# Four projections of the local attention moved between the last pieces of the grouped-head attention, and the input's shift moved to GpSimd

## The diff under test

The first four projections are issued by TensorE after the steps n = 14 and 15, at the head of step 16 and after step 17, where they stood after steps 16, 17, 18 and 19. ScalarE empties the first one after step 15, the next one between `rows` and `keep` of step 16, and the third at the end of step 16; the fourth comes behind step 17 as before. The sixth projection goes ahead of `group_tokens(3)`. GpSimd makes the four copies of the shift, one after the other, once its four sums and the products of the group's values are done; VectorE makes them no more in this place.

```diff
--- before.py
+++ after.py
@@ -241,6 +241,7 @@
         rt_full = sem("norms_turned")
         rt_rdy = sem("norms_copied")
         shift_rdy = sem("shifted")
+        half_shifted = sem("half_shifted")
         on_rdy = sem("heads_copied")
         q_apart = [sem("query_heads_apart_scalar"), sem("query_heads_apart_vector")]
         a_val = sem("group_values_ready")
@@ -509,6 +510,15 @@
                                     continue
                                 pool.tensor_tensor(dst, pc[:, j % 2, :], ps_[:, j % 2, :],
                                                    ALU.add).then_inc(sum_rdy, 1)
+                        if br < 0:
+                            pool.wait_ge(a_val, 1)
+                            pool.wait_ge(sum_rdy, 4)
+                            for c in range(CHUNKS):
+                                pool.tensor_copy(hT[0:64, cc(c)],
+                                                 xT[0:64, 1 + c * CH:1 + (c + 1) * CH]).then_inc(half_shifted, 1)
+                                pool.wait_ge(half_shifted, c + 1)
+                                pool.tensor_copy(hT[64:128, cc(c)], xT[64:128, c * CH:(c + 1) * CH]).then_inc(shift_rdy, 1)
+                                pool.wait_ge(shift_rdy, c + 1)
                         for t in range(TILES if br >= 0 else 0):
                             n = on(br, t)
                             pool.wait_ge(win_rec, n + 1)
@@ -630,19 +640,22 @@
                         for n in range(A_PIECES + 4):
                             if n % 2 == 0 and n + 2 < A_PIECES:
                                 group_scores(n + 2, 2)
+                            if n == 16:
+                                first_queries(2)
                             if 4 <= n:
                                 group_weigh(n - 4)
                             if 2 <= n < A_PIECES + 2:
                                 group_turn(n - 2)
                             if n >= 8 and n % 4 == 0:
                                 group_tokens((n - 8) // 4)
+                            if n in (14, 15, 17):
+                                first_queries({14: 0, 15: 1, 17: 3}[n])
                             if n >= 11 and n % 4 == 3 and n < A_PIECES:
                                 group_back((n - 11) // 4)
-                            if n >= A_PIECES:
-                                first_queries(n - A_PIECES)
                         first_queries(4)
+                        first_queries(5)
                         group_tokens(3)
-                        for k in range(5, B_QK):
+                        for k in range(6, B_QK):
                             first_queries(k)
                         group_back(2)
                         pe.wait_ge(shift_rdy, 2)
@@ -954,13 +967,16 @@
                                 probs(n)
                             if n >= 8 and n % 4 == 0:
                                 rows((n - 8) // 4)
+                            if n == A_PIECES:
+                                raw_tile(0, 0, 1)
                             if n >= 12 and n % 4 == 0:
                                 keep((n - 12) // 4)
                             if 2 <= n:
                                 lay(n - 2)
-                            if n >= A_PIECES:
-                                raw_tile(0, 0, n - A_PIECES)
-                        raw_tile(0, 0, 2)
+                            if n == A_PIECES - 1:
+                                raw_tile(0, 0, 0)
+                            if n == A_PIECES:
+                                raw_tile(0, 0, 2)
                         raw_tile(0, 0, 3)
                         rows(3)
                         raw_tile(0, 0, 4)
@@ -1303,9 +1319,6 @@
                         rotate(-1, c, k, u + c * 4 + 2 * k, tab_s[:, 4, cc(c)], tab_s[:, 5, cc(c)])
                         if j == 2:
                             apart(0)
-                    dve.wait_ge(a_val, 1)
-                    for c in range(CHUNKS):
-                        shift(c)
                     attention()
                     for w in range(2):
                         i = USE0["a_wo"] + w
```

## The computation

```python
xn = _layernorm(x)
x = x + _L0_attn_ref(xn, ...) + _L0_ffn_ref(xn, ...)

# _L0_attn_ref: 16 query heads of 8, 4 key heads, window 32
h = _layernorm(x, g1, b1)
q, k, v = h @ Wq + bq, h @ Wk + bk, h @ Wv + bv      # q, k rotated
attn = softmax(masked(q k^T / sqrt(8)));  x = x + (attn v) @ Wo + bo
return x + gelu(_layernorm(x, g2, b2) @ Wf1 + bf1) @ Wf2 + bf2

# _L0_ffn_ref, for each of 2 layers: 8 heads of 64, window 64
h = shift_token(x)            # second half of the features one token later
q, k, v = split(h @ wqkv);  q, k = l2norm(q) * qs, l2norm(k) * ks   # then rotated
x = x + local_attention(q, k, v) @ wo
h = _layernorm(shift_token(x)) * lg + lb
x = x + ((h @ w1 + b1)[a] * gelu((h @ w1 + b1)[g])) @ w2 + b2
```

## The kernel as it stood

| | |
|---|---|
| time, median of 3 | 1214.38 us |
| profiled execution: its own time | 1217.41 us |
| its span, first to last instruction | 1215.8 us |
| busy TensorE (PE) | 1013.1 us, 83% |
| busy VectorE (DVE) | 871.8 us, 72% |
| busy ScalarE (ACT) | 742.8 us, 61% |
| busy GpSimd (POOL) | 104.9 us, 9% |
| mean granted TensorE clock | 0.944 of full speed |

### One profiled run, no edit

How to read it: one execution, slowest core, us unless ns; L and a number is a source line. 1 busy time by engine, 2 the same in 40 slices (tenths; PEclk the granted TensorE clock), 3 DMA queues, 4 the chain that set the end, 5 groups by cost and what they waited for, 6 DMA issues and landing times. The chain is left out here.

```text
span 1215.8 us, 24641 instructions
## 1 busy us (share of the span) xinstructions
PE 1013.1 (83%) x9350; PEld 547.2 (45%) x9422; DVE 871.8 (72%) x1922; ACT 742.8 (61%) x1672; POOL 104.9 (9%) x100
## 2 busy tenths in 40 slices
PE   3998789778698888969869878987886997997796
PEld 3653543364364364326336336323634634532552
DVE  5769856984387985788448797588645699659863
ACT  0476875496256695648526668556843677756673
POOL 1100100020110020002020002000203001100110
PEclk9999899889899999989989989998998998999799
DMA  7014102400102400230010230033001033002300
GB/s 290 19 50 126 32 1 76 128 3 18 30 9 80 126 2 1 104 100 3 18 37 3 104 100 3 1 113 92 19 1 38 11 113 84 2 35 104 67 19 18
DMA packets 39201, 66.11 MB, mean 54 GB/s; under 512 B 5409, under 2 KB 19361, under 8 KB 37153
## 3 DMA queue, kind: packets, MB, share of 16 engines
q1 hardware_dynamic: 37920, 62.29, 16.6%
q10 hardware_dynamic: 1152, 2.10, 0.5%
HBM read 12.99 MB, written 2.10 MB: 12 GB/s over the span
## 5 line engine op out<-in xcount | busy, mean ns | idle before, releaser
L516 POOL TENSOR_TENSOR prob<-prob,recb 128x512 f32<-128x512 f32 x64 | 66.5, 1039 | 879.2 <-DVE recb L1255 879.2
L526 PE MATMUL bank<-hTz,wb_s 128*128 128x512 f32 x256 | 129.9, 610 | 0.0
L984 ACT ACTIVATE prob<-bank,negb,inv_norm 128x128 f32<-128x128 f32 x256 | 120.5, 570 | 1.3 <-DVE negb L1234 1.2
L918 ACT ACTIVATE raw<-bank,vec_s 128x512 f32<-128x512 f32 x128 | 88.2, 689 | 41.3 <-PE bank L526 24.4
L990 ACT ACTIVATE prob<-bank,negb,inv_norm 128x128 f32<-128x128 f32 x256 | 104.2, 592 | 0.0
L1175 DVE TENSOR_TENSOR pc<-raw,tab_s 128x512 f32<-128x512 f32 x128 | 87.6, 684 | 20.9 <-ACT raw L918 20.8
L1179 DVE TENSOR_TENSOR ps_<-rot,tab_s 128x512 f32<-128x512 f32 x128 | 87.7, 686 | 16.3 <-DMA rot<-raw 16.3
L526 PE MATMUL bank<-hTz,w_s 128*128 128x512 f32 (+1 forms) x192 | 87.8, 602 | 12.2 <-DVE hTz L1280 12.2
L1232 DVE TENSOR_REDUCE negb<-bank 128x8 f32<-128x1024 f32 x64 | 78.1, 1220 | 17.7 <-PE bank L688 16.6
L1154 DVE TENSOR_TENSOR qk<-pc,ps_ 128x512 f32<-128x512 f32 x128 | 87.6, 684 | 0.0
L702 PE MATMUL bank<-ident_s,prob 128*128 128x128 f32 x512 | 77.4, 293 | 7.2 <-POOL prob L516 7.2
(11 more groups left out here) (163 smaller groups left out, 1984.0 us busy)
## 6 DMA issues: line engine op xcount, KB each, us to landing
rot<-raw SPq DMA_DIRECT2D x256, 128.0 KB, 2.0
vS<-vB SPq DMA_DIRECT2D x24, 512.0 KB, 5.5
vS<-vB SPq DMA_DIRECT2D x8, 384.0 KB, 7.2
xn_tok<-x SPq DMA_DIRECT2D x5, 512.0 KB, 3.5
tab_s<-tabs SPq DMA_DIRECT2D x1, 2048.0 KB, 21.1
vS<-x SPq DMA_DIRECT2D x4, 512.0 KB, 3.7
out<-vS SPq DMA_DIRECT2D x8, 256.0 KB, 2.4
wb_s<-wb SPq DMA_DIRECT2D x1, 1536.0 KB, 16.7
```

What stands on the lines that cost most here:

```text
L526: mm = pe.matmul(bank[0:m, i % RING, 0:n], lhs, rhs, start=(q == 0), stop=(q == len(parts) - 1))
L918: act.activation(raw[:, jb % 4, :], bank[:, i % RING, :], ACT.Identity, scale=vec_s[:, g:g + 1]).then_inc(raw_rdy, 1)
L984: ins = act.activation(prob[:, t % 2, 0, h, :], s_bank[t % 2][:, 0, h * P:(h + 1) * P], ACT.Exp, bias=negb[:, t % 2, 0, h:h + 1], scale=qu ...
```

## A guess before measuring

TensorE's order of work, with ScalarE's releases between, was taken to set the pace; 0.5 us a round from the order and at most 0.1 from the shift, taken as 4 x 0.55 = 2.2 us, gave 1212.2 us, range 1208.2 to 1215.6.

## Timing with the edit

The kernel now needs 0.58% less time.

The changed kernel takes 1210.47 us (median of 13 runs, 1207.68 to 1213.77), the kernel before beside it 1217.32 us (median of 13, 1214.26 to 1223.84). The ratio is 0.9942, with a 95% interval of 0.9925 to 0.9959: 5.0 to 9.1 us faster. The profiled execution of the changed kernel took 1211.79 us, its span is 1209.8 us at a mean granted clock of 0.946.

The account below looks back on a forecast made before the run.

Parts of the forecast that it names:

- Starting VectorE about 3 us sooner buys little: VectorE's first rotation: an earlier start gains little, as chunk 1's second projection already makes it wait 0.24 us for exchanged rows.
- The gain is what TensorE's idle gaps shrink by: Changed stretch: gain comes from TensorE's waits, 1.43 us before piece 12's weighing and 0.90 us before `group_tokens(3)`.
- The delayed copy of the turned heads (`keep`): ScalarE before piece 12: `keep` 2.5 to 3 us later, weighing near 673.1, new gap about 1.4 us, nearly a wash.
- The order's size, 0.5 us: Projections after the pieces: seventh starts near 680.6 instead of 681.16, 0.5 us a round, the round's rest shifting with it.
- The shift, 0.1 us at most: Before the first maximum: VectorE freed of the shift's copies gains at most 0.1 us, as TensorE's scores end almost simultaneously.
- The slower case, pieces ending 0.5 us later: Last pieces: delayed `keep` and queued ScalarE copies end them about 0.5 us later each round, 1216.4 us; slower chance 0.14.

## Review

### Why the prediction was right in its direction and too small in its size

The prediction was 1212.2 us, 2.2 us below the 1214.38 us measured then: 0.5 us a round from the order and 0.1 us at most from the shift, summed as 0.55. The runs gave 1210.47 beside 1217.32 us, and the trace 1.2 and 0.20 us a round, 5.6 us in four rounds. The order alone, with the copies put back on VectorE, holds all of the 1.2 us (51.87 us for the stretch from the last piece's maximum to the first window maximum, against 53.08 before); the moved shift alone holds none of that (53.07).

That the measured time lies inside the range of 1208.2 to 1215.6 us, 1.7 us from the forecast, is in part luck: the three runs that the forecast started from lay 2.9 us below the median of the kernel before that was measured beside the changed one. Taken off 1214.38 us, the 6.9 us between the medians would give 1207.5 us, below the range, and the 5.6 us of the trace 1208.8.

**The main cause: two engines, TensorE and VectorE, set the end of the changed stretch within about a quarter of a microsecond of each other, and the new order moves both.** They meet where VectorE rotates the rows of chunk 1's second projection: 29.30 us after the last maximum before, with a wait of 0.24 us for the rows, and 28.10 us in the changed kernel, with a wait of 0.44 us. What follows takes 23.78 us in both, so the 1.2 us are gained up to there. TensorE reaches the seventh projection 1.1 us sooner, and VectorE starts its chain of rotations 2.6 us sooner, because ScalarE empties the first projection ahead of the last pieces' copies. With TensorE's new order but ScalarE's old one, TensorE came to the seventh projection even 2.1 us sooner than before, and the stretch still took 53.0 us: VectorE started 0.3 us later than before, had no wait after the first exchange, and came to those rows at 29.23 us with the rows lying ready. ScalarE's order is therefore needed for nearly all of the 1.2 us. With the sixth projection put back behind `group_tokens(3)` and VectorE starting as early as in the changed kernel, TensorE came to the transposes behind the eighth projection (`group_back(2)`) 0.38 us later and the stretch was 0.4 us longer: in the changed kernel TensorE is the one that sets the pace.

**"Starting VectorE about 3 us sooner buys little": wrong for this change.** The step reasoned from the wait of 0.24 us for the rows of chunk 1's second projection, by which VectorE is held by TensorE anyhow. A sooner start without TensorE's lead might indeed only lengthen that wait; no run has it. But a wait of 0.24 us at the end of a chain that had run almost unbroken for some 19 us says that VectorE has 0.24 us of slack, not that its start is free. Without the sooner start only 0.02 to 0.08 us of the 1.2 were left. After the change VectorE is 2.6 us ahead at first and 1.4 us at the grouped heads' sum (1.1 to 1.8 in the four rounds), and then waits for TensorE's tile through the exchange. What it gained beyond TensorE's lead is lost again.

**"The gain is what TensorE's idle gaps shrink by": right only with VectorE freed too, and short of the whole.** In the changed kernel the stretch shrank by 1.2 us and the seventh projection came 1.1 us sooner, while TensorE's gaps ahead of that projection shrank by 0.6 us. With ScalarE's old order TensorE's 1.43 us gap ahead of piece 12 disappeared and gained 0.02 to 0.08 us. The Trainium skill, page Perfetto Trace Analysis, section Optimization Strategy under Identifying Performance Opportunities, says to take the engine one optimises for, find its gaps and make what they wait for start sooner. The trace agrees for the changed kernel, and shows the limit in the run with ScalarE's old order.

**The delayed copy of the turned heads (`keep`): right, though its size came out by luck.** The weighing of piece 12 was put near 673.1 on the old round's times; it came at 671.03 + 1.85 = 672.88, with a new gap of 1.73 us (forecast about 1.4). Counted from the last maximum, `keep` starts at 6.52 us in place of 3.68, 2.84 us later (forecast 2.5 to 3). The forecast summed two copies and two squares at their full lengths, about 2.8 us. In the trace ScalarE's starts lie about 0.5 us apart, and the four take 2.09 us; the other 0.74 us come from the copy ahead of them (667.40), which waits for transposes that TensorE now makes behind a projection.

**The order's size, 0.5 us: mis-sized, measured 1.2.** The forecast let one gap of TensorE be refilled and the other one go, less a loss around the last pieces. That came about: the gaps between the last maximum and the seventh projection went from 1.43 + 0.90 = 2.33 us to 1.73. But the seventh projection, forecast at 680.6, came at 678.21 + 1.85 = 680.06, against 681.16 before. The rest is no gap: the same matmuls take 14.27 - 1.73 = 12.54 us in the new order and 15.37 - 2.33 = 13.04 before, by the profile's modelled ends, because their groups follow each other more closely; the last two weighings, for one, run back to back in 0.65 us together, where each took 0.43. The forecast had no term for this, and no run takes it apart. The sixth projection's move was taken as cover for the wait of `group_tokens(3)`. With the sixth put back, at most 0.2 us of that wait's 0.90 returned, as the fifth projection covers most of it by now; the move gives 0.4 us of the 1.2.

**The shift, 0.1 us at most: measured 0.20 us a round**, the time by which the first maximum had started late behind VectorE's last copy.

**The slower case, pieces ending 0.5 us later: the delay came, the loss did not.** Counted from the last maximum, the last weighing ended 0.8 us later (10.94 us in place of 10.12). But four projections were done by then where three had been, and the wait of 0.90 us behind them was gone, so the seventh projection still came 1.1 us sooner.

What stays open is the difference between 5.6 us from the trace and the 6.2 us at equal clock, or 6.9 us between the medians. It lies within the interval of 5.0 to 9.1 us, and the clock moves single runs by more than that.

### What to carry to other kernels

A short wait at the end of a long unbroken stretch of work is slack to be counted, not proof that the engine is free: where two engines end within a few tenths of a microsecond of each other, an order that speeds up one alone is worth those tenths at most. Before moving work on the engine with visible gaps, ask which engine's first input comes late, and move the producer that releases it as well. Size such a change over a stretch with fixed marks in every round of the trace; four rounds agreed here within 0.05 us, where whole runs of one kernel spread by 6 to 13 us.

### What the runs showed of the hardware

TensorE's clock accounts for most of the spread. The stretch of the pieces, from the first to the last maximum, in the four rounds of the changed kernel (windows view: stretch, length, busy time of each engine, PEclk, DMA share, GB/s):

```profile
47.00:73.18 26.18, 23.86 (x447) 17.37 (x450) 21.27 (x35) 16.35 (x32) 1.01 (x2) 0.87 0.01 2
343.97:370.14 26.17, 23.86 (x447) 17.37 (x450) 21.28 (x34) 16.35 (x32) 1.02 (x2) 0.87 0.01 2
639.19:663.94 24.75, 22.61 (x447) 16.27 (x450) 21.18 (x35) 16.55 (x32) 1.01 (x2) 0.93 0.01 2
934.61:958.74 24.13, 21.21 (x447) 15.35 (x450) 21.09 (x34) 16.58 (x32) 1.01 (x2) 1.00 0.01 2
```

The same work takes 24.13 us at a granted clock of 1.00, 24.75 at 0.93 and 26.17 at 0.87. The clock records behind these means know two levels only, full and half. The Trainium skill, page TensorE: Matmul & The Clock Gate, Part 1, says the same and gives them as 2.4 and 1.2 GHz; the trace agrees. A dip to half the clock in one round costs more than the whole change gives there (26.17 - 24.13 = 2.04 us in the second round, against 1.4), which is why kernels were compared by stretches of equal clock.

GpSimd's copies ran beside VectorE's first maximum and subtraction, which took 0.69 us each as they do alone. The Trainium skill, page SBUF — State Buffer, section Who interferes with whom, says that a VectorE instruction with at most one input in SBUF, outside its two-port modes, does not contend with GpSimd; these two read PSUM and at most one small SBUF tile, and the trace agrees.
